# Order of gathers, scatters and the shift split around the routed experts of a two-layer transformer block

**Trace summary.** The page is one execution under the profiler, slowest core; times in us unless marked ns, Lnnn a source line. Parts: engine busy times, 40 slices in busy tenths (PEclk is TensorE's granted clock), DMA queues, the critical chain, the costliest instruction groups (busy, mean ns, idle before and its releaser), DMA issues.

```text
span 1757.7 us, 34731 instructions
## 1 busy us (share of the span) xinstructions
PE 1448.2 (82%) x9799; PEld 733.8 (42%) x9799; DVE 1152.5 (66%) x3992; ACT 948.7 (54%) x2082; POOL 732.6 (42%) x880
## 2 busy tenths in 40 slices
PE   5688888888886998988985699715898999994996
PEld 2123333233222444444443688701344444442675
DVE  4688888989807889888873011115888988863343
ACT  1177667777743656665662455402566666662432
POOL 5313213232404557776656211173666655421122
PEclk9999999999957999999996899956999999995998
DMA  3634433334402332333301344323333333300431
GB/s 80 173 105 103 122 73 85 103 103 121 97 25 67 76 72 46 74 72 82 85 13 35 115 136 136 97 50 84 77 70 83 86 81 74 74 2 13 105 103 45
DMA packets 92496, 142.52 MB, mean 81 GB/s; under 512 B 15351, under 2 KB 79054, under 8 KB 87438
## 3 DMA queue, kind: packets, MB, share of 16 engines
q1 hardware_dynamic: 84046, 102.04, 25.4%
q0 software_dynamic: 8272, 38.42, 6.8%
HBM read 90.44 MB, written 66.85 MB: 89 GB/s over the span
## 4 chain that ended last, share of the span: by engine, by line
PE 61%; DVE 11%; issue 11%; ACT 6%; POOL 5%; DMA 4%; SPq 2%; DVEq 0%; ACTq 0%; POOLq 0%
PE bank L1756 14%; PE bank L1741 12%; PE bank L1726 7%; PE bank L1689 5%; PE bank L1878 4%; ACT work L1008 4%; PE bank L1848 3%; PE bank L1855 3%; PE bank L1893 3%; DVE bank L1353 3%; DVE row_max L1356 2%; PE bank L1614 1%; DMA stacks<-shift 1%; DVE row_max L1353 1%; PE bank L1667 1%
## 5 line engine op out<-in xcount | busy, mean ns | idle before, releaser
L1008 ACT ACTIVATE work<-bank 128x512 f32<-128x512 f32 (+3 forms) x1536 | 677.4, 492 | 431.5 <-PE bank L1741 419.9
L1353 DVE CUSTOM_DVE_ANT_0 bank<-bank,mask_q 128x512 f32<-128x512 f32 (+3 forms) x1024 | 479.3, 508 | 121.1 <-PE bank L1726 75.1
L1726 PE MATMUL bank<-stacks 48*128 48x512 bf16 (+4 forms) x1536 | 478.3, 344 | 78.1 <-DVE row_max L1353 30.3
L1741 PE MATMUL bank<-stacks 50*128 50x512 bf16 (+4 forms) x1536 | 471.6, 341 | 67.5 <-ACT work L1008 50.3
L1356 DVE TENSOR_REDUCE row_max<-bank 128x1 f32<-128x512 f32 x512 | 323.7, 680 | 62.9 <-PE bank L1726 61.6
L1756 PE MATMUL bank<-work,Vt 128*32 128x512 f32 (+3 forms) x3072 | 344.8, 522 | 11.3 <-ACT av_sb L1014 7.3
L1741 PEld LDWEIGHTS bank<-stacks 128*128 128x128 bf16 (+1 forms) x1536 | 140.4, 100 | 431.2 <-ACT work L1008 320.0
L801 POOL TENSOR_SCALAR_AFFINE_SELECT work<-work 128x512 f32<-128x512 f32 x256 | 163.4, 638 | 306.9 <-ACT work L1008 305.9
L1726 PEld LDWEIGHTS bank<-stacks 112*128 112x128 bf16 (+1 forms) x1536 | 139.4, 98 | 174.7 <-DVE row_max L1353 76.3
L1353 DVE DVE_READ_ACCUMULATOR2_ANT row_max<- 128x1 f32 x1024 | 140.2, 137 | 0.1
L1501 DVE TENSOR_TENSOR work<-bank,qk_f 128x256 f32<-128x256 f32 x39 | 16.6, 425 | 151.5 <-PE bank L1878 151.5
(11 more groups left out here) (228 smaller groups left out, 1782.2 us busy)
## 6 DMA issues: line engine op xcount, KB each, us to landing
stacks<-q_parts_dram SPq DMA_DIRECT2D x48, 384.0 KB, 5.9
stacks<-k_parts_dram SPq DMA_DIRECT2D x48, 384.0 KB, 5.4
work<-in_L_ffn_e_w_dram POOLq DMA_DIRECT2D x39, 256.0 KB, 2.9
q_parts_dram<-q_parts SPq DMA_DIRECT2D x48, 192.0 KB, 2.7
w_sb<-in_L_ffn_e_w_dram SPq DMA_DIRECT2D x32, 256.0 KB, 3.0
q_parts_dram<-q_parts SPq DMA_DIRECT2D x48, 128.0 KB, 2.7
stacks<-shift SPq DMA_DIRECT2D x384, 2.0 KB
k_parts_dram<-k_parts SPq DMA_DIRECT2D x32, 192.0 KB
```

The lines of the kernel that those rows point to most:

```text
L1008: act.activation(probs(ph, step)[:, second_head(ph, n), :], bank_k(ph, u)[:, 0:w], ACT.Exp, scale=SCALE).then_inc(s["exp_done"], 1)
L1353: dve.tensor_tensor_reduce(bank_q(ph, v)[:, 0:w], bank_q(ph, v)[:, 0:w], mask_q[:, S - w:S], 1.0, NEG, ALU.add, ALU.max, row_max[:, at:at ...
L1726: pe.matmul(bank_q(ph, v)[:, 0:w], queries[rows_, h // 2, c * P:(c + 1) * P], Ks[q][rows_, h // 2, 0:w], start=True, stop=True).then_inc(s ...
L1741: pe.matmul(bank_k(ph, u)[:, 0:S - lo], Ks[q][rows_, h // 2, c * P:(c + 1) * P], queries[rows_, h // 2, lo:S], start=True, stop=True).then ...
```

**Starting point.**

| | before |
|---|---|
| median of 3 executions | 1745.22 us (1741.92 to 1747.16) |
| profiled execution, its own time | 1759.2 us |
| its span | 1757.7 us |
| mean granted TensorE clock | 0.914 |
| TensorE busy | 1448.2 us (82%) |
| VectorE busy | 1152.5 us (66%) |
| ScalarE busy | 948.7 us (54%) |
| Pool busy | 732.6 us (42%) |
| chain that ended last, by engine | PE 61%, DVE 11%, issue 11%, ACT 6%, POOL 5%, DMA 4% |
| scalar_tensor_tensor of the shift split (L1368), 96 of them | mean 288 ns |

**Task.**

```python
def _L0_ffn_ref(x, ...):                      # B=8, T=512, D=128, 16 heads, 8 experts, top 2
    for l in range(2):
        x = x + _attn(_ln(x, ln1_w[l], ln1_b[l]), wq[l], wk[l], wv[l], wo[l], ...)   # causal
        h = _ln(x, ln2_w[l], ln2_b[l])
        moe = _token_moe if l % 2 == 0 else _seq_moe
        x = x + moe(h, gate_w[l], gate_b[l], e_w1[l], e_b1[l], e_w2[l], e_b2[l])
    return x

h = _layernorm(x) * (1 + ca) + sa
x = x + ga * _L0_attn_ref(h, ...)             # not causal
h = _layernorm(x) * (1 + cb) + sb
x = x + gb * _L0_ffn_ref(h, ...)
```

**Modification.** In layer 0's last body (i = 8) Pool issues scatters 4 to 7 of batch 6 beside scatters 0 to 3; they stood behind that body. Behind the blocks Pool gathers batch 0, normalises it, issues three gathers of batch 1, splits batch 0's queries and keys, issues the other five, normalises batch 1 and then gathers batch 2; before, all 24 gathers came first. VectorE takes the statistics of each of the first two batches right after finishing its tokens. In layer 1's first body `finish_tokens` moves from steps 1 and 2 to steps 6 and 7, and the statistics from steps 3, 5, 6, 7, 9 to steps 8 to 12. The first instruction of the shift split becomes a scalar_tensor_tensor that adds zeros read from `mask_q`.

```diff
--- before.py
+++ after.py
@@ -842,6 +842,8 @@
                                     route_gap(i - 2)
                                 if k in SCATTER_STEPS:
                                     route_scatter(i - 2, SCATTER_STEPS.index(k))
+                                    if i == NB:
+                                        route_scatter(i - 2, SCATTER_STEPS.index(k) + 4)
                             if routed_at(ph, i, 3) and k in SCATTER_STEPS_NEXT:
                                 route_scatter(i - 3, SCATTER_STEPS_NEXT.index(k) + 4)
                             if k == 2 and cur:
@@ -901,8 +903,6 @@
             link(pool.memset(upto, 1.0))
             pool.affine_select(out=upto, in_=upto, compare_op=ALU.is_ge, fill=0.0, base=0, pattern=[[1, E], [-1, E]],
                                channel_multiplier=0).then_inc(s_const, 1)
-            for n in range(4, 2 * TC):
-                route_scatter(NB - 2, n)
             route_before(NB - 1)
             route_gap(NB - 1)
             for n in range(2 * TC):
@@ -916,13 +916,20 @@
                     .then_inc(w1_loaded[j % WSLOT], 16)
             for n in range(2):
                 pool.wait_ge(y_rows_out[n], 16 * ((NBLK + 1 - n) // 2))
-            for b in range(3):
-                for m in range(2 * TC):
-                    fetch(b, b % 2, m)
-            for piece in READY:
+            for m in range(2 * TC):
+                fetch(0, 0, m)
+            for piece in READY[0:3]:
                 ready1(piece, NB, 0)
+            for m in range(3):
+                fetch(1, 1, m)
+            for piece in READY[3:9]:
+                ready1(piece, NB, 0)
+            for m in range(3, 2 * TC):
+                fetch(1, 1, m)
             for piece in READY[0:3]:
                 ready1(piece, NB + 1, 1)
+            for m in range(2 * TC):
+                fetch(2, 0, m)
             run1()
             wait(pool, layer[1].s["residual_done"], 2 * NB)
 
@@ -1363,7 +1370,8 @@
                     wait(dve, s["max_T"], m - 1)
                     t = shift_tok[g % 2]
                     rm = row_max[:, 16 * g:16 * g + 16].rearrange("p (c h) -> p c h", h=HG)
-                    dve.tensor_scalar(t[:, :, 0, :], rm, -1.0, None, ALU.mult).then_inc(s["shift_half"], 1)
+                    zero = mask_q[:, 0:TC * HG].rearrange("p (c h) -> p c h", h=HG)
+                    dve.scalar_tensor_tensor(t[:, :, 0, :], rm, -1.0, zero, ALU.mult, ALU.add).then_inc(s["shift_half"], 1)
                     dve.wait_ge(s["shift_half"], m + 1)
                     dve.scalar_tensor_tensor(t[:, :, 1, :], rm, -1.0, t[:, :, 0, :], ALU.mult, ALU.subtract)\
                         .then_inc(s["shift_split"], 1)
@@ -1406,6 +1414,8 @@
                         handed_over(dve, ph, b, ("xn_ready", NB), ("stats_done", NB))
                         if ph is layer[0] and isinstance(b, int) and b < 2:
                             dve.wait_ge(outer.s["tail_done"], b + 2)
+                        if ph is layer[1]:
+                            settled(tok["finished"], b - NB + 1)
                     stats_of(b, piece)
 
                 def run(follow=None):
@@ -1429,12 +1439,14 @@
 
                                 if (k, n) in GATE_PIECES and routed_at(ph, i, 2):
                                     route_gate(i - 2, GATE_PIECES[k, n])
-                                if ph is layer[1] and cur and k in (1, 2) and not (isinstance(i, int) and i >= 2 * NB - 2):
-                                    finish_tokens(i + (2 - NB), q, k - 1, n)
-                                    if (k, n) == (2, HG - 1) and not (isinstance(i, int) and i >= 2 * NB - 4):
+                                late = 5 if ph is layer[1] and i == NB else 0
+                                if ph is layer[1] and cur and k - late in (1, 2) and i < 2 * NB - 2:
+                                    finish_tokens(i + (2 - NB), q, k - late - 1, n)
+                                    if (k - late, n) == (2, HG - 1) and i < 2 * NB - 4:
                                         place_of(i + (4 - NB), q)
-                                if n == 0 and k in STATS_STEPS:
-                                    after_next(STATS_STEPS.index(k), i, q, cur)
+                                steps = (8, 9, 10, 11, 12) if late else STATS_STEPS
+                                if n == 0 and k in steps:
+                                    after_next(steps.index(k), i, q, cur)
                                 if n == 1 and k == 0 and prev:
                                     copy_shift(i - 1, G - 1)
                                 elif n == 1 and k and k % TC == 0 and cur:
@@ -1508,7 +1520,6 @@
                     for c in range(TC):
                         finish_tokens(b, b, m, c)
                 place_of(b + 2, b)
-            for b in range(2):
                 for piece in range(TC + 1):
                     ready1(piece, NB + b, b)
             run1()
```

**Estimate beforehand.** The prediction took one chain, carried by Pool, to bound the stretch between the last expert block and layer 1. Its sum was 1745.2 - 13.5 (gathers) + 3.8 (scatters) - 3.5 (split) = 1732.0 us, between 1724 and 1740.

**Outcome.** Change in run time: -0.48%.

| | before | after |
|---|---|---|
| median of 15 executions each | 1742.71 us | 1734.34 us |
| ratio, 95% interval | | 0.9952, 0.9933 to 0.9970 |
| profiled execution, its own time | 1759.2 us | 1729.16 us |
| its span | 1757.7 us | 1727.6 us |
| mean granted TensorE clock | 0.914 | 0.933 |

The account below looks back on a forecast made before the run.

Parts of the forecast that it names:

- The gathers: Behind the expert blocks: Pool normalises batch 0 14.6 us earlier, three gathers fit its 5.74 us wait; counted as -13.5 us.
- The 1 us set aside: Behind the expert blocks: 13.5 us taken of the 14.6, because the extra gathers share the DMA engines.
- Batch 1: Before layer 1's first scores: batch 1 should be normalised at about 1184, just before scores at about 1187.
- The scatters: Layer 0's last body: four more 1.26 us scatters before batch 7's rstd add 4.1 us, 0.3 come back; +3.8 us.
- The shift split: First instruction falls from 435 ns to its twin's 288: about 14 us of VectorE over 96, a quarter counted, -3.5 us.
- The way to a slower time: Layer 1's first body: Pool still gathering batch 2, DMA delays stacks and batch 1; 13.5 us lost, near 1749; slower 0.03.

**Why the gain came, and where the prediction was right and wrong.**

The main cause of the measured 8.4 us (5.2 to 11.7) is the order of Pool's work behind the expert blocks. Pool used to issue all 24 gathers of the first three batches, 1.25 us each, before it normalised batch 0, though layer 1's first scores need batch 0 alone. From the first gather to that normalisation it took 29.90 us, after the change 15.35, and the 35.6 us from there to the first scores stayed as they were; the stage fell from 65.45 to 51.00 us. With this part alone the kernel took 0.9906 of the time before (0.9872 to 0.9940), 16 us less, and the stage 51.04 us. The stage lost 14.4 us; the 2 us beyond that lie inside the interval of the time.

**The gathers, forecast at -13.5.** Batch 0 was to be normalised 14.6 us earlier, the three gathers issued meanwhile to fit into Pool's wait for the projections, and the scores to follow at the same distance. All three held: the stage shrank by 14.45 us, and Pool still waited 1.98 us (5.74 before) after the three gathers. The 1 us set aside for gathers and stacks sharing the DMA engines was not needed. Batch 1, forecast to be normalised 3 us ahead of the scores, was ready 0.2 us ahead of them, as its five late gathers took 5.7 us to land: no time was lost, but none was left. The stacks were not delayed either: from batch 0's normalisation to the first scores it was 35.65 us, and 35.55 before.

**The scatters, forecast at +3.8.** Four scatters of batch 6 moved ahead of the last batch's rstd were to push a serial chain (rstd, normalise, transpose, logits, choice, ranks, table) by their issue time less Pool's 0.98 us of slack, while they had cost almost nothing where they stood, under the gating work of TensorE and VectorE. The stage bears this out. The time from the last residual to the first block fill grew from 27.29 to 31.19 us, +3.9. With the scatters alone it grew to 31.92 and the kernel took 1.0025 (0.9993 to 1.0057). With the scatters put back and the rest of the change kept it took 0.9907 (0.9874 to 0.9940) instead of 0.9952. So the size rests on the stage, 3.9 to 4.6 us; the times agree with it in sign.

**The shift split, forecast at -3.5: the step that failed.** The shift split is a pair of VectorE instructions: the first was a tensor_scalar, the second is a scalar_tensor_tensor of the same shape. The prediction took the mean of this second one, 288 ns, for what the first instruction of the pair would cost in that form, 14 us of VectorE in all, a quarter of it on the path. The form was not what made it slow. After the change it averaged 412 ns instead of 435, and 410 with this part alone, about 2 us of VectorE in all; with this part alone the kernel took 0.9986 (0.9953 to 1.0020). The instruction is long where Pool works: in the trace of before the 25 first instructions that overlapped no Pool instruction took at most 0.175 us, while 69 of the 96 took over 0.2 us, 20 of them over 0.4, and every one of the 69 overlapped a Pool instruction. So did all 25 second instructions over 0.4 us. The twin's lower mean was no price of its form: it comes second. In 44 of the 69 pairs whose first instruction waited the second found the way free and took its short 0.17 us; in the other 25 it waited too, and in no pair did it wait alone. The Trainium skill, "SBUF — State Buffer", section "Who interferes with whom", says that on Trainium2 a VectorE instruction in a 2-port mode, which tensor_scalar can enter, contends with GpSimd, and one with two SBUF inputs contends with a GpSimd instruction that reads SBUF, while tensor_reduce does not contend. The trace agrees: written as a tensor_reduce the same step took 169 ns, 172 at most, and the second instruction, which reads two tensors, took over part of the waits: its mean rose from 288 to 324 ns.

**The sum.** With the measured parts, the split taken as 0 as its run cannot be told from that, it is -14.4 + 3.9 + 0 = -10.5 us, within the measured 5.2 to 11.7; the forecast's -13.2 (1745.2 to 1732.0) lay 1.5 us outside it, and without the split's 3.5 us it would have been -9.7, inside. The median of 1734.34 us came within 2.3 us of the forecast 1732 partly by luck: the gain was 4.8 us smaller than forecast, but the 15 executions of the kernel before had a median 2.5 us lower (1742.71) than the three that the forecast started from (1745.22).

**The way to a slower time** was that Pool would still be gathering batch 2 when layer 1's first body needs it, and give the gain back. Pool did issue gathers until 1190.8, 13.6 us into that body, but its first mask there starts at 1202.19, after 3.41 us in which Pool waited for ScalarE; the fourth shift split of that body came 43.2 us behind the first scores, within the 42.1 to 43.4 us of the kernels with the old order.

**What to carry to other kernels.**

When one engine carries a serial stretch in which the others idle, list what the next stage needs first and let that engine do only this; the rest of its issues may fit under the waits of the chain (here 16 of 24 gathers had stood ahead of it for batches that nobody read yet, and putting them behind cost the chain nothing that the stage shows). By the same reading, work gains nothing by being moved "earlier" into a gap that is one microsecond wide when it already stands in one that is five wide (here 0.98 and 4.85 us). An instruction's mean in the profile is no cost of its form: compare its minimum and its longest instances, and look what the other engine ran beside them, before a twin with a lower mean is taken as a price.

**What the runs showed of the hardware.**

- A VectorE instruction of 128x16 elements, 0.17 us by itself, took 2.42 us while Pool ran three instructions in a row (1.28, 0.64 and 1.16 us): it was not let in between them, but ran when the last one ended (683.89 beside 683.85). Four instances with three Pool instructions beside them stand in that trace (2.32 to 2.42 us). So VectorE can lose more than the one instruction that it meets.
- Of the two forms that contend there, neither is better: 2.42 us for the tensor_scalar, 2.41 for the scalar_tensor_tensor, beside the same three Pool instructions; a tensor_reduce with a negated output ran in 0.17 us beside the first of the three.
- An indirect DMA of 128 rows costs Pool 1.25 to 1.27 us from one issue to the next, and its data was usable 2.6 us after the last issue when no other transfers ran (1135.04 to 1137.65, DMA engines 19% busy), 5.7 us while stores and loads of the stacks were under way (1163.97 to 1169.63, DMA engines 94% busy).
- Two executions of the same outer-phase stretch took 58.2 and 47.6 us at a mean granted clock of 0.62 and 0.90, where 1 is the upper level of 2.4 GHz and 0.5 the lower of 1.2 GHz: 10.6 us, more than the whole effect of this change, and the reason for comparing by stages.
